# A graph layer with experts: the list of tokens per expert slot built by matmuls instead of bucket scatters

### Which function is being tuned?

```python
def gnn(x, src, dst, ...):            # on the layernormed x
    deg = segment_sum(1, dst)
    neigh = segment_sum(x[src], dst) / maximum(deg, 1)
    h = x @ W_self + b_self + neigh @ W_neigh
    h = layernorm(h) * gamma + beta
    return where(h >= 0, h, alpha * h) + x

def ffn(x):                           # on the layernormed result, "x2"
    top_vals, top_idx = top_k(x @ gate_weight.T, 2)
    routing_w = softmax(top_vals)
    mask = any(top_idx[:, :, None] == arange(16), axis=1)
    h = silu(einsum('td,efd->tef', x, w1))
    h_mean = einsum('tef,te->ef', h, mask) / maximum(sum(mask, axis=0), 1)[:, None]
    y_mean = einsum('ef,edf->ed', h_mean, w2)
    return einsum('tk,tkd->td', routing_w, y_mean[top_idx])

x = x + gnn(layernorm(x), ...)
out = x + ffn(layernorm(x), ...)
```

### What was edited?

`bucket` is gone. SyncE stores every x2 tile to `x2_d` in HBM when it is made in the edge stage; row 0 of `x2_d` is zero and token t has row t + 1. Each token's row number becomes its place in the list of all slots: slot (row / 128) and lane (row % 128). For each of the 98 (choice, tile) pairs, VectorE makes a matrix that is one at the token's slot (in pieces of 14 matrices), and VectorE and GpSimd make one that holds the token's number within a block of 16 tiles at the token's lane; a matmul of the two adds the tokens into a slots-by-lanes map in PSUM, one quarter of a bank per block. VectorE merges the four blocks, TensorE transposes the map, and the result is the list of indices. GpSimd gathers each of the 114 slots from `x2_d` into SBUF by it; the transposing DMA now reads SBUF, and the two TensorE slots read the gathered rows directly. Of the 16 w1 experts VectorE splits one before the list and 15 after it. Fourteen x1 tiles instead of eight come back after the expert stage.

```diff
+            def store_x2(it, b, rows=P):
+                j = HALF * it + b
+                sp.wait_ge(d_x2, 2 + j + 1)
+                sp.nop(nofuse=True)
+                sp.dma_start(x2_d[ds(j * P + 1, rows), :].unsqueeze(1), slots16[0:rows, ds(j, 1), :]).then_inc(d_x2st, 16)
...
+            store_x2(LAST, 0, TAIL)
 
 
             for e in range(STAGES, EXPERTS):
                 load_raw(e)
 
 
-            sp.wait_ge(e_cnt, 1)
-            scattered(sp)
             sp.wait_ge(v_lo, EXPERTS)
-            sp.wait_ge(e_n, 1)
-            zeros = zero[:, :].bitcast(f16)
-            for e in range(0, EXPERTS, 2):
-                at = sp.value_load(fillrow[0:1, e:e + 1], min_val=e * CAP, max_val=e * CAP + N)
-                sp.dma_start(bucket[ds(at, P), :], zeros).then_inc(e_fill, 16)
-            sp.wait_ge(e_fill, 16 * EXPERTS)
-            sp.wait_ge(e_done, 1)
-
+            sp.wait_ge(d_lg, TILES)
 
             with sp.Fori(0, SLOTS // RING) as it:
                 for b in range(RING):
-                    k = RING * it + b
-                    at = sp.value_load(rowk[0:1, ds(k, 1)], min_val=0, max_val=DUMMY)
-                    if b in BY_PE:
-                        n = BY_PE.index(b)
-                        sp.wait_ge(f_t, len(BY_PE) * it + n + 1)
-                        sp.dma_start(xf[:, n, :], bucket[ds(at, P), :]).then_inc(f_x[b], 16)
-                    else:
+                    if b not in BY_PE:
+                        k = RING * it + b
+                        sp.wait_ge(f_g[b], 16 * (it + 1))
+                        sp.nop(nofuse=True)
                         sp.wait_ge(f_mm, k + 1)
                         sp.nop(nofuse=True)
-                        sp.dma_start_transpose(xft[:, b, :, :, :].rearrange("p a c n -> p (a c) n"), bucket[ds(at, P), :]
-                                               ).then_inc(f_x[b], 16)
+                        sp.dma_start_transpose(xft[:, b, :, :, :].rearrange("p a c n -> p (a c) n"), xf[:, b, :]).then_inc(f_x[b], 16)
...
-            for n, (t0, count) in enumerate(BATCH):
-                pool.wait_ge(d_row, n + 1)
-                pool.nop(nofuse=True)
-                for i in range(t0, t0 + count):
-                    r = rows_of(i)
-                    for k in range(2):
-                        pool.indirect_dma_start(
-                            out=bucket[:, :], in_=slots16[0:r, i, :], in_offset=None,
-                            out_offset=bass.IndirectOffsetOnAxis(ap=row[0:r, k, i:i + 1], axis=0),
-                        ).then_inc(d_sc[i // HALF % 2][k][i % HALF], 16)
-
-
-            scattered(pool)
+            pool.wait_ge(d_zero, 16)
+            pool.wait_ge(d_t2, TILES)
+            pool.wait_ge(d_x2st, 16 * TILES)
             pool.memset(sums[:, :, :], 0.0).then_inc(f_zero, 1)
+            pool.wait_ge(i_row, 1)
+            for n in range(MAPS):
+                for j in range(n * MAPPED + MAPPED // 2, (n + 1) * MAPPED):
+                    t = j % TILES
+                    last = pool.tensor_scalar(hots_lo[:, j, :], iota_row[:, :], lof[:, j:j + 1], token[:, t:t + 1], ALU.is_equal, ALU.mult)
+                last.then_inc(i_low, 1)
+
+            pool.wait_ge(i_idx, 1)
+            for k in range(SLOTS):
+                it, b = divmod(k, RING)
+                if it:
+                    if b in BY_PE:
+                        pool.wait_ge(f_t, len(BY_PE) * it + BY_PE.index(b) + 1)
+                    else:
+                        pool.wait_ge(f_x[b], 16 * it)
+                pool.indirect_dma_start(
+                    out=xf[:, b, :], out_offset=None, in_=x2_d[:, :],
+                    in_offset=bass.IndirectOffsetOnAxis(ap=idx2[:, k:k + 1], axis=0)).then_inc(f_g[b], 16)
 
...
             for e in range(EXPERTS):
+                if e == STAGES:
+                    take_turned(TILES - 1)
                 w1_high(e)
...
 
             spread(1, 5, 3)
             gate(TILES - 2)
+            pe.wait_ge(w_scale, 3)
+            place(0)
             turn_x2(TILES - 1)
             place(1)
             gate(TILES - 1)
             place(2)
 
...
+            pe.matmul(ps[:, 3, 0:EXPERTS], ones[0:EXPERTS, :], kbase[:, :], start=True, stop=True)
+            pe.matmul(ps[0:EXPERTS + 1, 3, 64:65], before[0:EXPERTS, :], es[0:EXPERTS, 1:2], start=True, stop=True).then_inc(e_base, 1)
             pe.wait_ge(e_reach, 1)
-            pe.matmul(ps[:, 0, 0:SLOTS], ones[0:EXPERTS + 1, :], reach[:, :], start=True, stop=True)
-            pe.matmul(ps[0:1, 1, 0:SLOTS], es[0:EXPERTS + 1, 3:4], reach[:, :], start=True, stop=True).then_inc(e_list, 1)
+            pe.matmul(ps[:, 3, 128:128 + SLOTS], ones[0:EXPERTS + 1, :], reach[:, :], start=True, stop=True).then_inc(e_list, 1)
+
+            pe.matmul(ps[:, 4, :], zero16[:, 0:P], zero16[:, 0:D], start=True, stop=True, skip_group_check=True)
+            for n in range(MAPS):
+                pe.wait_ge(i_low, n + 1)
+                pe.wait_ge(i_lo, n + 1)
+                for j in range(n * MAPPED, (n + 1) * MAPPED):
+                    block = j % TILES // BLOCK
+                    last = pe.matmul(ps[0:SLOTS, 4, block * P:(block + 1) * P], hots_hi[:, j, 0:SLOTS], hots_lo[:, j, :],
+                                     start=False, stop=True, skip_group_check=True)
+            last.then_inc(i_map, 1)
+            pe.wait_ge(i_met, 1)
+            pe.transpose(ps[:, 5, 0:SLOTS], idxf[0:SLOTS, :], ident[0:SLOTS, 0:SLOTS]).then_inc(i_turn, 1)
 
 
...
             def w1_low(e):
                 dve.wait_ge(v_hi, e + 1)
                 dve.scalar_tensor_tensor(w1[:, e, :, 1, :], stage2[:, e % STAGES, :, :], wscale[:, 3:4], w1[:, e, :, 0, :],
                                          ALU.mult, ALU.subtract).then_inc(v_lo, 1)
 
-            for e in range(EXPERTS):
-                w1_low(e)
-            count += ln.n
-
-
-            ln = Count(dve, v_link, count)
             E1 = EXPERTS + 1
             dve.wait_ge(e_cnt, 1)
-            ln.link(dve.tensor_copy(es[0:EXPERTS, 0:1], ps[0:EXPERTS, 6, 0:1]))
-            ln.link(dve.tensor_tensor(fillrow[0:1, :], ps[0:1, 7, 0:EXPERTS], ecap[0:1, :], ALU.add))
-
+            ln.link(dve.tensor_copy(es[0:EXPERTS, 0:1], ps[0:EXPERTS, 2, 0:1]))
             ln.link(dve.tensor_scalar(steps49[:, :], steps49[:, :], es[0:EXPERTS, 0:1], None, ALU.is_lt))
-            dve.tensor_reduce(es[0:EXPERTS, 1:2], steps49[:, :], X, ALU.add).then_inc(e_n, 1)
-
+            ln.link(dve.tensor_reduce(es[0:EXPERTS, 1:2], steps49[:, :], X, ALU.add))
+            dve.tensor_scalar(kbase[:, :], before[0:EXPERTS, 0:EXPERTS], es[0:EXPERTS, 1:2], float(P), ALU.mult, ALU.mult).then_inc(e_n, 1)
+            dve.wait_ge(c_away, STEPS + 3)
+            ln.link(dve.memset(rowf[:, :, :], float(NOWHERE)))
             dve.tensor_tensor(top[:, 1, :], top[:, 1, :], top[:, 0, :], ALU.subtract).then_inc(g_ex, 1)
-
+            w1_low(0)
+            dve.wait_ge(e_base, 1)
+            ln.link(dve.tensor_copy(kbaseb, ps[:, 3, 0:EXPERTS]))
+            dve.tensor_copy(es[0:E1, 2:3], ps[0:E1, 3, 64:65])
+            for n in range(len(BATCH)):
+                rows_to(n)
+            flat_row = rowf.rearrange("p k t -> p (k t)")
+            ln.link(dve.tensor_copy(row, flat_row))
+            ln.link(dve.tensor_scalar(row_hi, row, 7, None, ALU.logical_shift_right))
+            ln.link(dve.tensor_scalar(row_lo, row, P - 1, None, ALU.bitwise_and))
+            ln.link(dve.tensor_copy(hi16, row_hi))
+            dve.tensor_copy(lof, row_lo).then_inc(i_row, 1)
+            dve.wait_ge(i_row, 1)
+            dve.tensor_scalar(reach[:, :], iota_row[0:E1, 0:SLOTS], es[0:E1, 2:3], None, ALU.is_ge).then_inc(e_reach, 1)
+            dve.wait_ge(d_x2st, 16 * TILES)
+            for n in range(MAPS):
+                some = slice(n * MAPPED, (n + 1) * MAPPED)
+                dve.tensor_tensor(hots_hi[:, some, :], iota16[:, :].unsqueeze(1).to_broadcast([P, MAPPED, P]),
+                                  hi16[:, some].unsqueeze(2).to_broadcast([P, MAPPED, P]), ALU.is_equal)
+                for j in range(n * MAPPED, n * MAPPED + MAPPED // 2):
+                    t = j % TILES
+                    last = dve.tensor_scalar(hots_lo[:, j, :], iota_row[:, :], lof[:, j:j + 1], token[:, t:t + 1], ALU.is_equal, ALU.mult)
+                last.then_inc(i_lo, 1)
+            dve.wait_ge(i_map, 1)
+            ln.link(dve.tensor_copy(idxf[0:SLOTS, :], ps[0:SLOTS, 4, 0:P]))
+            for block in range(1, BLOCKS):
+                found = ps[0:SLOTS, 4, block * P:(block + 1) * P]
+                ln.link(dve.tensor_scalar(met[0:SLOTS, :], found, 0.0, float(block * BLOCK * P), ALU.is_gt, ALU.mult))
+                ln.link(dve.tensor_tensor(idxf[0:SLOTS, :], idxf[0:SLOTS, :], met[0:SLOTS, :], ALU.add))
+                added = dve.tensor_tensor(idxf[0:SLOTS, :], idxf[0:SLOTS, :], found, ALU.add)
+                if block + 1 < BLOCKS:
+                    ln.link(added)
```

(102 more changed lines are left out.)

39 lines of the change are left out of this document (10 added, 29 removed).

### What did one profiled run look like?

One profiled execution on the slowest core, in us unless ns is written; L12 is line 12 of the kernel. 1 busy time (PEld: TensorE's weight loads), 2 busy tenths in 40 slices (PEclk: granted clock), 3 DMA queues, 4 the chain that ended last, 5 costly groups with the idle time before them and its releaser, 6 DMA issues. The chain is left out here.

```text
span 1788.6 us, 35867 instructions
## 1 busy us (share of the span) xinstructions
PE 1190.5 (67%) x6988; PEld 593.9 (33%) x6996; DVE 1012.6 (57%) x2884; ACT 763.2 (43%) x1730; POOL 990.6 (55%) x1191
## 2 busy tenths in 40 slices
PE   4989899998656655656556656666610027888886
PEld 2545444444222222222222223444410014444522
DVE  6775145456665655565565655655874026666616
ACT  3455455556444444444444444666623002222202
POOL 4223376767777777777777777777667720000000
PEclk9999999999887898778998888999965559999985
DMA  5444477777788777777777777778648579855547
GB/s 194 144 149 143 149 232 231 240 229 238 247 252 249 230 229 228 226 229 225 229 236 227 225 226 230 231 233 258 206 174 330 205 204 255 208 135 135 170 159 279
DMA packets 217688, 385.40 MB, mean 215 GB/s; under 512 B 103440, under 2 KB 103442, under 8 KB 217560
## 3 DMA queue, kind: packets, MB, share of 16 engines
q0 software_dynamic: 75776, 244.16, 44.7%
q1 hardware_dynamic: 131452, 122.03, 22.6%
q10 hardware_dynamic: 10332, 17.82, 3.2%
HBM read 295.40 MB, written 68.59 MB: 204 GB/s over the span
## 5 line engine op out<-in xcount | busy, mean ns | idle before, releaser
L551 POOL DMA_INDIRECT work<-table,work x832 | 820.6, 986 | 294.8 <-issue 235.2
L874 PE MATMUL ps<-work 128*128 x2056 | 571.3, 429 | 340.4 <-DMA work<-table,work 325.6
L874 PEld LDWEIGHTS ps<-work 128*128 128x128 f16 x2056 | 216.2, 106 | 583.4 <-issue 438.4
L643 ACT ACTIVATE work<-iota_row,work 128x128 f16<-128x128 f32 x1040 | 331.3, 390 | 31.4 <-ACT work L649 21.9
L649 ACT ACTIVATE work<-work,ones 128x512 f16<-128x512 f16 x259 | 185.3, 716 | 315.7 <-PE ps L877 315.5
L775 PE MATMUL ps<-wparts,slots 128*128 128x512 f16 x1176 | 274.6, 384 | 10.9 <-DVE slots L1151 10.9
L963 PE MATMUL ps<-work,wparts 128*128 x456 | 156.3, 384 | 106.3 <-DMA wparts<-bucket 87.6
L1237 DVE TENSOR_SCALAR inv<-ps 128x1 f32 (+2 forms) x49 | 7.8, 158 | 354.4 <-PE ps L877 353.8
L775 PEld LDWEIGHTS ps<-wparts,slots 128*128 128x128 f16 x1176 | 115.8, 99 | 139.1 <-DVE slots L1151 13.4
L720 ACT ACTIVATE work<-work,wscale 128x256 f32<-128x256 f32 x114 | 57.9, 508 | 172.3 <-DVE work L1425 172.3
L562 POOL DMA_INDIRECT bucket<-slots,row x98 | 103.1, 1052 | 41.6 <-issue 29.5
(11 more groups left out here) (261 smaller groups left out, 1442.3 us busy)
## 6 DMA issues: line engine op xcount, KB each, us to landing
work<-in_x SPq DMA_DIRECT2D x96, 256.0 KB, 2.7
work<-in_w_t SPq DMA_DIRECT2D x32, 512.0 KB, 11.2
work<-table,work POOLq DMA_INDIRECT x832
table<-work SPq DMA_DIRECT2D x48, 256.0 KB, 2.0
x_d<-work SPq DMA_DIRECT2D x48, 256.0 KB
slots<-x_d ACTq DMA_DIRECT2D x48, 256.0 KB
out_x<-slots SPq DMA_DIRECT2D x48, 256.0 KB
wparts<-bucket SPq DMA_DIRECT2D x38, 256.0 KB, 2.7
```

The source lines that it names most:

```text
L551: pool.indirect_dma_start(out=gath[:, g % GRING, w, :], out_offset=None, in_=table[:, :], in_offset=bass.IndirectOffsetOnAxis(ap=idx_all[: ...
L643: last = act.activation(away[:, par, w, :], iota_row[:, :], ACT.Abs, bias=negd[:, ds(GT * k + w, 1)])
L874: pe.matmul(ps[:, ds(bank, 1), :], hot[:, s, w, :], gath_row[:, ds(at + (2 * w + half) * D, D)].unsqueeze(1), start=False, stop=True, skip ...
```

### How long did it take before?

| | us |
|---|---|
| median of three runs | 1791.56 |
| the profiled execution | 1790.35 |
| its span in the profile | 1788.6 |
| TensorE busy | 1190.5 (67%) |
| VectorE busy | 1012.6 (57%) |
| GpSimd busy | 990.6 (55%) |
| ScalarE busy | 763.2 (43%) |
| GpSimd's 832 table gathers: busy, mean of one, idle before them | 820.6, 0.986, 294.8 (issue 235.2) |
| granted TensorE clock from 1340 to 1463 us, and from 1572 to 1681 us | 0.50 and 1.00 of full speed |

### Faster or slower?

Slower: a run takes 1.1% more time than it did.

The changed kernel takes 1814.18 us (median of 14 runs, 1797.06 to 1825.01), the kernel before 1793.05 us (14 runs, 1783.70 to 1798.44). The ratio is 1.011 with a 95% interval of 1.0081 to 1.0139: slower by about 20 us. The profiled execution of the changed kernel took 1820.85 us (span 1819.1), 6.7 us over its median, and that of the kernel before 1790.35 us; the two spans differ by 30.5 us.

A forecast was written before the change was run, and what follows sets the result against it. It took a serial chain between edge and expert stage, with GpSimd's bucket scatters, as the bound, and the expert loop as filled by transfers: 1791.5 - 46 + 13 + 5 + 2 = 1765.5, predicted 1765 us, 1728 to 1803 in 8 of 10.

The forecast's parts named there:

- 46 us saved before the expert stage: Between edge and expert stage: bucket scatters and zero fills leave the serial chain, first transposed slot near 1417, saving 46 us.
- 13 us more in the loop: Expert loop: 13 us added because 238 us of transfer time stands above the 218 us the loop took.
- 5 behind it: After the expert loop: six more x1 tiles loaded there cost 5 us.
- 2 in the edge stage: Edge stage: 12.8 MB of x2 stores cost 2 us, since GpSimd's gathers pace that stage.
- SyncE's lost value loads cannot help a loop filled by transfers: Expert loop: SyncE loses its value loads, but this gains nothing because transfers of 238 us exceed the loop's 218 us.
- the time of all packets (238 us): Expert loop: 133 + 33 - 33 + 105 = 238 us of transfer time, with 114 gathers costing 105 us.
- near 1373 us: Before the expert stage: the list of indices stands near 1373 us, after row arithmetic, VectorE's comparisons and 5 us of further work.
- row arithmetic: After the last x2 in the edge stage: row arithmetic lasts to about 1338 us.
- its 29 us for VectorE's matrices: Building the list on VectorE: 7 wide comparisons at 2.2 us and 49 narrow ones at 0.27 us, 29 us together.
- The w1 splits after the list: Between list and first transpose: fifteen w1 experts take 40 us, scaled from sixteen in 42.5 us, ending at 1413.
- The strongest way to slower: Expert loop: crowded transfers stretch the six-slot gather, transpose, matmul round from 11.5 to 15 us; 19 rounds cost 66 us.

### Why was the prediction wrong?

The forecast was 1765 us, 28 us less than before; measured was 1814 us, about 20 us more. It summed 46 us saved before the expert stage against 13 us more in the loop, 5 behind it and 2 in the edge stage. Two terms failed: the 46 us came out as 18, and the 13 us as 47. Behind the second stands a wrong view of what limits the loop.

**The main cause.** The list did bring the expert stage forward, by 18.0 us in the traces (first expert matmul at 1445.0 instead of 1463.0 us), but the expert loop grew from 227.2 to 274.1 us. The growth lies mostly in its first 120 us: 38 slots done instead of 59. There the 35 x1 tile loads run beside the new gathers. With the x1 loads moved behind the loop, the first 120 us did 58 slots again, the loop fell to 235.1 us and the whole kernel to 1783.2 us, below the kernel before. With the loads left in place and the transposes reading HBM without waiting for gathers, the first 120 us did 39 slots with all gathers running and 64 with four of six left out. So neither the x1 loads without the four gathers nor the gathers without the x1 loads slow this part; together they cost about 41 us (21 slots at 1.95 us) in the execution profiled. One that has both and reads HBM in its transposes did 45 slots, so the size is known to some 7 slots only. The wait for the gathers is not what makes it slow, for without it the slots were as few. Whether the DMA engines are truly full there or the transfers only land later is open. For it speaks that the changed kernel moved as much over those 120 us as the kernel before, 204 against 210 GB/s, with two transfers for each transposed slot instead of one; against it, that another variant moved up to 287 GB/s later in the loop.

**Why the rest of the loop gained nothing.** The forecast said that SyncE's lost value loads cannot help a loop filled by transfers. That step failed. It added up the time of all packets (238 us), found it above the 218 us of the loop and took that as the limit, spread over the whole loop; why it then added 13 us and not the 20 between them it does not say. But without the wait of the transposes for the gathers, and with every gather still running, the later part did 51 slots in 80 us at a DMA share of 1.13 to 1.15, and TensorE alone was its chain of waits. Packet time over 100% was no limit. The loop before was paced by SyncE's issuing, and not by transfers: so its chain of waits shows, in its first 120 us, of which the first 80 had a DMA share of 1.04 to 1.10, and from 1560 to 1574 us (totals by line; L453 is the transpose's issue, L445 a value load):

```profile
by line: SPq L453 43.9%; SPq L445 23.7%; issue 20.1%; SPq L449 6.9%; PE ps L963 1.6%; SPq L442 1.2%; SPq L451 1.0%; PE ps L965 0.7%; SPq L448 0.6%; SPq L452 0.6%
```

```profile
by line: SPq L453 55.0%; SPq L445 24.0%; issue 19.8%; SPq L449 5.9%; SPq L451 1.2%; SPq L442 1.0%; SPq L452 0.6%; SPq L448 0.5%
```

The change did take that limit away: with four of six slots not gathered and no wait for gathers the loop took 201.9 us. In its place came the cycle of gather and transpose through one buffer, 12.8 us a turn on average over the six turns read. That happens to be about the pace of before (41 slots in 80 us both times). The wait for the gather costs some 32 us: 1807.6 us with it, 1776.1 us without, both with the transposes reading HBM. Giving the transposed slots a second buffer each won only 12 us, so how much of the 32 is due to the single buffer is not shown.

**The list was 32 us late.** The forecast put it near 1373 us; it stood at 1405. Seven of the 32 us are row arithmetic, ready at 1345 instead of 1338. The other 25 are one omission: its 29 us for VectorE's matrices was right (27.5 us measured), but it left out the other 49, on GpSimd, which took 54.2 us and ended the chain. One of them takes 0.80 us when VectorE is idle. The seven that met one of VectorE's seven wide comparisons took 2.94 to 3.38 us. Those that met only the narrow ones took 0.84 to 0.87 us, as this one from 1355.3 us on, between two wide comparisons that ended at 1354.8 and began at 1356.6:

```profile
L573 POOL TENSOR_SCALAR slots<-iota_row,work,token x1: 867/867/867, 1355.3 to 1355.3; 128x128 f16<-128x128 f32 x1
```

So the group costs its own time plus that of the wide work beside it: 49 x 0.80 + 14.0 = 53.2 us, against 54.2 measured. With 18.4 us of w1 splits placed beside them too, the same sum is 71.6 us, and they took 72.4. The Trainium skill states a cause, in "SBUF — State Buffer", section "SBUF: two separate sides": a VectorE instruction in a 2-port mode, or with two SBUF inputs beside a GpSimd instruction that reads SBUF, and the GpSimd instruction lock one port pair for a whole instruction, and the other one waits. The wide comparison and the split have two tensor inputs, the narrow comparison has one. By that rule a GpSimd matrix beside one wide comparison should take their sum, an estimate of 0.80 + 2.01 = 2.8 us from the trace's durations; the median of 2.95 us agrees, and so do the narrow comparisons, which hardly slow it.

**The w1 splits after the list** were forecast at 40 us and took 33.6 us (1405.3 to 1438.9), paced by their loads: the first three were staged already, and the other twelve came in four turns of three, each a load of 4.3 to 6.0 us, a ScalarE split of 1.16 us and a VectorE split of 1.3 us. With the 32 us from the list less these 6 us, and some 2 us more from there to the first matmul, the 46 us saved became 18.

**The small terms.** Five us for six more x1 tiles behind the loop came out at 1.6, and two us for the x2 stores in the edge stage at none that shows: the last x2 tile was written at 1317.1 us, 1.6 us earlier than before.

**The other side.** The strongest way to slower named in the forecast was this ring of gather, transpose and matmul, at 15 us a round over 19 rounds and 1819 us in all. The ring is there in the trace, and the time came close, but the form did not: 120 us of slow rounds, about 19 us each, and then rounds of 11.7 us, the old length. That the total is near 1819 us is in part luck, for this sum still had the full 46 us saved before the loop.

### What carries over to other kernels?

When a stage loses its issue limit, ask which cycle of transfers through one buffer comes next, and add the landing times around it: here gather plus transpose, 12 to 13 us a turn, ate what SyncE had gained. Put bulk loads that nobody needs soon away from a stage fed by such a cycle; here moving them behind it gained 31 us, the 7 us that they cost there included. Count the work of both engines when it is split between VectorE and GpSimd, and add to GpSimd's share the time of VectorE's wide instructions with two inputs beside it. By the durations here all 98 narrow matrices on VectorE would take about 14.0 + 2 x 13.5 = 41 us instead of 54; this is an estimate, and no run tested it.

### What did the runs show of the hardware that was not expected?

- A GpSimd tensor_scalar of 128x128 took 0.80 us alone, 0.84 to 0.87 us beside VectorE's tensor_scalar of the same shape, and 2.94 to 3.38 us beside VectorE's 2.0 us tensor_tensor. Over the whole group 18.4 us of added scalar_tensor_tensor work on VectorE made it 18.2 us longer.
- The summed packet time of the DMA queues can exceed 100% without limiting: 1.13 to 1.15 at up to 287 GB/s, with TensorE on the chain of waits. The share alone did not tell this part from the slow one, where it was 1.10 to 1.14. In the kernel before it was 1.04 to 1.10 over 80 us with SyncE's issues on the chain.
- A transpose out of SBUF instead of HBM made no difference that the runs resolve (ratios 1.011 and 1.0079 with overlapping intervals); its landing time rose from 3.3 to 5.6 us with the gathers beside it, and was 6.2 us from HBM in the run that kept the wait.
